# A graph network on one core: the first dense part in pairs of groups, and weights and edge masks set up by one joint program

**Profiler page.** The page is one execution under the profiler, slowest core; times in us unless marked ns, Lnnn a source line. Parts: engine busy times, 40 slices in busy tenths (PEclk is TensorE's granted clock), DMA queues, the critical chain, the costliest instruction groups (busy, mean ns, idle before and its releaser), DMA issues. The chain is left out here.

```text
span 2627.8 us, 42406 instructions
## 1 busy us (share of the span) xinstructions
PE 2131.8 (81%) x12041; PEld 1495.2 (57%) x12041; DVE 1878.1 (71%) x5169; ACT 1560.3 (59%) x3752; POOL 1568.2 (60%) x1289
## 2 busy tenths in 40 slices
...
GB/s 26 91 145 159 152 157 153 154 113 73 93 129 147 151 138 129 156 124 148 215 220 193 168 190 175 189 113 85 131 121 128 132 128 114 86 42 35 85 153 103
DMA packets 232922, 344.36 MB, mean 131 GB/s; under 512 B 68279, under 2 KB 86224, under 8 KB 232691
## 3 DMA queue, kind: packets, MB, share of 16 engines
...
## 5 line engine op out<-in xcount | busy, mean ns | idle before, releaser
L721 POOL TENSOR_TENSOR db_rs<-db_ve,half 128x4 f32<-128x4 f32 x98 | 129.7, 1324 | 510.7 <-DVE db_ve L788 510.4
L78 ACT ACTIVATE da_h<-da_x,da_nm,da_rs 128x128 f32<-128x128 f32 x784 | 322.4, 490 | 66.2 <-DVE da_nm L72 65.5
L482 POOL TENSOR_TENSOR da_rs<-da_ve,half 128x4 f32<-128x4 f32 x294 | 314.5, 1082 | 65.4 <-DVE da_ve L615 62.6
L99 PE MATMUL db_pa<-w,db_c1t 128*128 128x130 f32 x1568 | 235.6, 294 | 0.0
L412 DVE BATCH_NORM_STATS2 da_st<-da_x 128x6 f32<-128x256 f32 x588 | 223.1, 421 | 8.2 <-DMA da_x<-in_x_dram 5.9
L563 PE MATMUL da_p<-ident,da_h 128*128 128x128 f32 x1176 | 173.0, 286 | 63.1 <-DVE da_x L650 36.6
L768 PE MATMUL db_pa<-db_ht,w 128*128 128x512 f32 x392 | 205.2, 649 | 20.5 <-ACT db_ht L736 20.5
L99 PEld LDWEIGHTS db_pa<-w,db_c1t 128*128 128x128 f32 x1568 | 197.2, 196 | 24.6 <-issue 1.6
L516 ACT ACTIVATE da_ht<-da_p 128x512 f32<-128x512 f32 x294 | 168.4, 595 | 44.8 <-PE da_p L563 42.1
L563 PEld LDWEIGHTS da_p<-ident,da_h 128*128 128x128 f32 x1176 | 143.1, 148 | 81.4 <-DVE da_h L66 37.4
L2296 POOL DMA_INDIRECT src<-t,e_at x100 | 121.0, 1210 | 106.8 <-POOLq L401 71.0
...
## 6 DMA issues: line engine op xcount, KB each, us to landing
...
```

Of the source, the lines that this page charges most:

```text
L78: last = act.activation(out[:, j, :], x[:, j, :], ACT.Relu, bias=nm[:, j:j + 1], scale=rs[:, j:j + 1])
L99: last = pe.matmul(pa[:, j, 0:D + 2], ct[:, c, j, :], w.w4[:, c, :], start=False, stop=j % 2 == 1 and c == w.C3 - 1)
L482: pool.tensor_tensor(at(RS, u)[:, :], at(VE, u)[:, :], w.half[:, 0:TG], ALU.pow).then_inc(rstd_ready[k], 1)
L721: pool.tensor_tensor(at(RS, u)[:, :], at(VE, u)[:, :], w.half[:, 0:TG], ALU.pow).then_inc(rstd_ready, 1)
```

**Timings so far.**

| | us |
|---|---|
| median time of three runs | 2626.64 |
| the profiled execution's own time | 2629.5 |
| its span | 2627.8 |
| PE busy | 2131.8 (81%) |
| DVE busy | 1878.1 (71%) |
| POOL busy | 1568.2 (60%) |
| ACT busy | 1560.3 (59%) |
| L482 POOL, the power for 1/std, 294 times | 314.5 |
| L412 DVE, statistics of `da_x`, 588 times | 223.1 |

**Computes.**

```python
x = x + gat(h, W0, 4 heads)        # z: softmax over edges and self loop; 0.5 z + 0.7 z sigmoid(z)
x = x + relu([h, sum(edge_attr)] @ W1 + b1) @ W2 + b2
x = x + leaky_relu(((h + sum h[src]) / (1 + max(count, 1))) @ W.T + b)
x = x + (leaky(gat(leaky(gat(h, W1, 4 heads)), W2, 1 head)) + h)
```

**Patch.** In `dense_first` the loop runs over 49 pairs of groups. Every stage is placed twice in a pair (`a` and `b`), except the variance, the power on POOL and the shift, which are done once for a pair, 8 columns wide. Each pair has one set of small statistics tiles; there are three such sets, for five of one group before. Buffers for `x` and `x2` go from 4 to 5, for `x1` from 3 to 4. The tables of `dense_first`, `p0`, `q0` and `l01` in `PLAN` are new, and with them the order of the stages. In the set-up, weights and masks share one block: on each engine the masks' program runs up to its `yield`, then the weights' program, then the rest of the masks' (on VectorE and TensorE the selection loop). The arithmetic is the same.

```diff
-    NS, NH, NT, NQ = 4, 3, 2, 5
+    NS, NT, NQ = 5, 2, 3
+    pairs = groups // 2
-    X1, X3 = fl.sb("x1", [P, TG, D], 3), fl.sb("x3", [P, TG, D], 3)
+    X1, X3 = fl.sb("x1", [P, TG, D], 4), fl.sb("x3", [P, TG, D], 3)
-    small = norm_stages(fl, groups, range(3), NQ)
+    small = norm_stages(fl, 2 * TG, range(3), NQ)
...
-                past(pool, h_ready[k], u + 1 - NQ)
-                pool.tensor_tensor(at(RS, u)[:, :], at(VE, u)[:, :], w.half[:, 0:TG], ALU.pow).then_inc(rstd_ready[k], 1)
+                past(pool, h_ready[k], 2 * (u + 1 - NQ))
+                pool.tensor_tensor(at(RS, u)[:, :], at(VE, u)[:, :], w.half[:, :], ALU.pow).then_inc(rstd_ready[k], 1)
...
-                act.wait_ge(shift_ready[k], u + 1)
+                part = slice(TG * (u % 2), TG * (u % 2) + TG)
+                act.wait_ge(shift_ready[k], u // 2 + 1)
...
             def stage(u):
-                dve.wait_ge(bn_ready[k], u + 1)
+                dve.wait_ge(bn_ready[k], 2 * (u + 1))
                 past(dve, rstd_ready[k], u + 1 - NQ)
                 dve.tensor_scalar(at(VE, u)[:, :], moments(at(ST, u))[:, :, 2], 1.0 / D, EPS, ALU.mult, ALU.add)
...
-    "dense_first": (106.5, 11.08, {
...
+    "dense_first": (83.3, 23.75, {
...
+def halves(stage, name):
+
+    return [(lambda v, b=b: stage(2 * v + b), name + "ab"[b]) for b in range(2)]
...
+def set_up(nc, weights, edges):
+
+    def between(engine, eng):
+        parts = edges[engine](eng)
+        next(parts)
+        weights[engine](eng)
+        next(parts, None)
...
-        w = load_weights(nc, ctx, a)
-        e = load_edges(nc, ctx, w, a)
+        ph = Phase(nc, "mask")
+        e = edge_buffers(nc, ctx, a)
+        w = load_weights(nc, ctx, ph.ctx, a)
+        load_edges(nc, ph, e, w, a)
+        set_up(nc, w.programs, e.programs)
+        ph.end()
```

More of the change, by code:

```diff
@@ L105, with keep, kept, load_weights @@
     pass
-def load_weights(nc, ctx, a):
+def keep(programs, engine):
+    def kept(program):
+        programs[engine] = program
+    return kept
+def load_weights(nc, ctx, tmp, a):
     w = Net()
@@ L138, in load_weights @@
     w.half = sb("half", [P, 2 * TG])
[L139 to L252, removed]
@@ new lines, in load_weights @@
+    w2raw, b0, b1b, b4 = (tmp.enter_context(nc.sbuf_tensor(n, [P, D], F32)) for n in ("w2raw", "b0", "b1b", "b4"))
+    att = [tmp.enter_context(nc.sbuf_tensor(f"att{k}", [P, n], F32))
+           for k, n in enumerate((D, D, C3 * P, C3 * P, D, D))]
+    prod = tmp.enter_context(nc.sbuf_tensor("prod", [P, 8, C3 * P], F32))
+    w2t = tmp.enter_context(nc.psum_tensor("w2t", [P, D + 1], F32))
+    lpart = [tmp.enter_context(nc.sbuf_tensor(f"lpart{k}", [3, 1, D + 2], BF16)) for k in range(3)]
+    lpartf = [tmp.enter_context(nc.sbuf_tensor(f"lpartf{k}", [3, 1, D + 2], F32)) for k in range(3)]
@@ new lines, in load_weights @@
+    lrest = tmp.enter_context(nc.sbuf_tensor("lrest", [3, 1, D + 2], F32))
+    lsum = tmp.enter_context(nc.sbuf_tensor("lsum", [3, 1, D + 2], F32))
+    part = [tmp.enter_context(nc.sbuf_tensor(f"part{k}", [3, 3, D], BF16)) for k in range(3)]
+    partf = [tmp.enter_context(nc.sbuf_tensor(f"partf{k}", [3, 3, D], F32)) for k in range(3)]
+    rest = tmp.enter_context(nc.sbuf_tensor("rest", [3, 3, D], F32))
+    parts_sum = tmp.enter_context(nc.sbuf_tensor("parts_sum", [3, 3, D], F32))
+    part_step = tmp.enter_context(nc.semaphore("part_step"))
@@ new lines, in load_weights, with rows @@
+    loaded = tmp.enter_context(nc.semaphore("weights_loaded"))
+    ident_step = tmp.enter_context(nc.semaphore("ident_step"))
+    prod_ready = tmp.enter_context(nc.semaphore("prod_ready"))
+    w2_turned = tmp.enter_context(nc.semaphore("w2_turned"))
+    programs = {}
+    def rows(ap):
+        return ap.rearrange("(a n) -> a n", a=1).to_broadcast([P, ap.shape[0]])
+    loads = [
+        (w.w0[:, 0:D], a["L0_gnn_W"]), (w.w1x[:, :], a["L1_gnn_W1"][0:D, :]),
+        (w.w1e[:, :], a["L1_gnn_W1"][D:2 * D, :]), (w.w1b[:, :], a["L1_gnn_W2"]),
+        (w2raw[:, :], a["L2_gnn_W"]), (w.w3[:, 0:C3 * P], a["L3_gnn_W1"]),
+        (w.w4[:, :, 0:D], a["L3_gnn_W2"].rearrange("(c p) n -> p c n", p=P)),
+        (b0[:, :], rows(a["L0_gnn_bias"])), (w.b1[:, :], a["L1_gnn_b1"].rearrange("(p a) -> p a", a=1)),
+        (b1b[:, :], rows(a["L1_gnn_b2"])), (w.b2[:, :], rows(a["L2_gnn_b"])),
+        (b4[:, :], rows(a["L3_gnn_bias2"])),
+    ] + [(w.b3[:, c:c + 1], a["L3_gnn_bias1"][c * P:(c + 1) * P].rearrange("(p a) -> p a", a=1))
+         for c in range(C3)] + [
+        (t[:, :], rows(a[n].rearrange("h d -> (h d)"))) for t, n in zip(att, (
+            "L0_gnn_att_src", "L0_gnn_att_dst", "L3_gnn_att_src1", "L3_gnn_att_dst1",
+            "L3_gnn_att_src2", "L3_gnn_att_dst2"))]
@@ new lines, in _ @@
+    @keep(programs, "sync")
+    def _(sp):
+        for dst, src in loads:
+            sp.dma_start(dst, src).then_inc(loaded, 16)
+    @keep(programs, "gpsimd")
+    def _(pool):
+        pool.memset(w.half[:, :], -0.5)
+        pool.memset(w.ones[:, :], 1.0)
+        pool.memset(w.ident[:, :], 0.0).then_inc(ident_step, 1)
+        pool.wait_ge(ident_step, 1)
+        pool.affine_select(out=w.ident[:, :], in_=w.ident[:, :], compare_op=ALU.not_equal, fill=1.0,
+                           base=0, pattern=[[-1, P]], channel_multiplier=1).then_inc(ident_step, 1)
@@ new lines, in _, with link @@
+    @keep(programs, "tensor")
+    def _(pe):
+        pe.wait_ge(ident_step, 2)
+        pe.wait_ge(loaded, 16 * len(loads))
+        pe.transpose(w2t[:, 0:D], w2raw[:, :], w.ident[:, :]).then_inc(w2_turned, 1)
+    @keep(programs, "vector")
+    def _(dve):
+        dve.wait_ge(loaded, 16 * len(loads))
+        folds = [(w.w0[:, 0:D], att[0][:, :], H0, w.w0[:, D:D + H0]),
+                 (w.w0[:, 0:D], att[1][:, :], H0, w.w0[:, D + H0:D + 2 * H0]),
+                 (w.w3[:, 0:C3 * P], att[2][:, :], H3, w.w3[:, C3 * P:C3 * P + H3]),
+                 (w.w3[:, 0:C3 * P], att[3][:, :], H3, w.w3[:, C3 * P + H3:C3 * P + 2 * H3])]
+        for c in range(C3):
+            folds.append((w.w4[:, c, 0:D], att[4][:, :], 1, w.w4[:, c, D:D + 1]))
+            folds.append((w.w4[:, c, 0:D], att[5][:, :], 1, w.w4[:, c, D + 1:D + 2]))
+        for n, (weight, row, heads, out) in enumerate(folds):
+            width = weight.shape[1]
+            dve.tensor_tensor(prod[:, n, 0:width], weight, row, ALU.mult).then_inc(prod_ready, 1)
+        for n, (weight, row, heads, out) in enumerate(folds):
+            width = weight.shape[1]
+            dve.wait_ge(prod_ready, n + 1)
+            last = dve.tensor_reduce(out, prod[:, n, 0:width].rearrange("p (h d) -> p h d", h=heads), AX, ALU.add)
+        last.then_inc(prod_ready, 1)
+        dve.wait_ge(prod_ready, len(folds) + 1)
+        dve.wait_ge(w2_turned, 1)
+        dve.tensor_copy(w.w2[:, :], w2t[:, 0:D])
+        dve.tensor_scalar(w.w2h[:, :], w2t[:, 0:D], 0.5, None, ALU.mult)
+        chain = Chain(dve, part_step)
+        def link(ins):
+            chain.upto(chain.add(ins))
+        link(dve.memset(lrest[:, 0, D:D + 2], 0.0))
+        link(dve.tensor_copy(lrest[:, 0, 0:D], b4[0:3, :]))
+        for k in range(3):
+            link(dve.tensor_copy(lpart[k][:, :, :], lrest[:, :, :]))
+            link(dve.tensor_copy(lpartf[k][:, :, :], lpart[k][:, :, :]))
+            if k < 2:
+                link(dve.tensor_tensor(lrest[:, :, :], lrest[:, :, :], lpartf[k][:, :, :], ALU.subtract))
+        link(dve.tensor_scalar(lsum[:, :, :], lpartf[0][:, :, :], w.ident[0:3, 0:1], None, ALU.mult))
+        for k in (1, 2):
+            link(dve.scalar_tensor_tensor(out=lsum[:, :, :], in0=lpartf[k][:, :, :], scalar=w.ident[0:3, k:k + 1],
+                                          in1=lsum[:, :, :], op0=ALU.mult, op1=ALU.add))
+        dve.tensor_copy(w.b4_parts[:, :], lsum[:, 0, :])
+        dve.wait_ge(ident_step, 2)
+        for k, bias in enumerate((b0, b1b, w.b2)):
+            link(dve.tensor_copy(rest[:, k, :], bias[0:3, :]))
+        for k in range(3):
+            link(dve.tensor_copy(part[k][:, :, :], rest[:, :, :]))
+            link(dve.tensor_copy(partf[k][:, :, :], part[k][:, :, :]))
+            if k < 2:
+                link(dve.tensor_tensor(rest[:, :, :], rest[:, :, :], partf[k][:, :, :], ALU.subtract))
+        link(dve.tensor_scalar(parts_sum[:, :, :], partf[0][:, :, :], w.ident[0:3, 0:1], None, ALU.mult))
+        for k in (1, 2):
+            link(dve.scalar_tensor_tensor(out=parts_sum[:, :, :], in0=partf[k][:, :, :], scalar=w.ident[0:3, k:k + 1],
+                                          in1=parts_sum[:, :, :], op0=ALU.mult, op1=ALU.add))
+        dve.tensor_copy(w.bias_parts[:, :, :], parts_sum[:, :, :])
+        dve.memset(w.b0_parts[:, D:D + 2 * H0], 0.0)
+        dve.tensor_copy(w.b0_parts[:, 0:D], parts_sum[:, 0, :])
@@ L465, in store @@
             return stage
-        yield from paced(groups, plan, [
-            (load, "load"), (store(t2_dram, H[2], h_ready[2], h2_stored), "keep2"),
```

(190 more changed lines are left out.)

102 lines of the change are left out of this document (19 added, 83 removed), and 29 rows, old and new, of the table PLAN.

**Estimate beforehand.** VectorE was taken to bind until about 720 us, TensorE behind it. From 2626.6 us, 13 for the set-up and 15 for the pairs (about 15 early, 3 late, about 3 given back) came off: 2598.6, predicted 2599, range 2575 to 2637.

**Effect.** The kernel now needs 1.2% less time.

The changed kernel takes 2597.56 us (median of 6 runs, 2590.99 to 2609.48), the kernel before in the same comparison 2630.48 us (6 runs, 2625.63 to 2639.69). The ratio is 0.9878, with a 95% interval of 0.9852 to 0.9904: by it the change is 32 us faster (1.2%), between 25 and 39 us. The prediction said 2599 us. Where a gain against the kernel before is given in us here, it comes from such a ratio, which compares runs taken together; a difference of two medians from different comparisons can be off by some us (the kernel before had medians of 2624.42 to 2630.48 us).

What follows compares the result with a forecast made beforehand.

Steps and rivals of the forecast that it cites:

- The set-up: Before the selection loop: edge masks fit into VectorE's idle 15.95 us during weight loads; gain 13 us, all on the path.
- The 2 us taken off for later weight loads: In the set-up: 2 us subtracted from the 15.1 us gain, since four edge loads go out ahead of the weight loads.
- GpSimd loses half of its powers, off the path: Paired groups: GpSimd loses half of its 314.5 us of powers, with no gain in time counted for it.
- VectorE binds until about 720 us, so its 42 us are worth 15: Paired groups: halved variances and shifts save VectorE 42 us; some 24 fall due up to 720 us, about 15 count.
- The price: Up to about 720 us: TensorE lags VectorE by 5 us per 250, which leaves about 15 us of gain.
- Behind 720 us I count 3: Late part of the stage, where TensorE leads: VectorE's saving from the pairs is worth only 3 us.
- The feared other side, a worse order: New stage tables: 0.4 us lost per group over 98 groups, 39 us, giving 2653 us; chance of slower 0.13.

**Why the prediction was right in its total and wrong in its mechanism.**

**The total.** 2599 us was forecast and 2597.56 us measured: 32 us faster (1.2%) where 28 us were expected. The set-up gave 10.5 us of this. The rest, 19 us by the medians and 22 by the ratios, comes from the pairs, and its main cause is the work that the wider powers took off GpSimd: with each power written again as two of 4 columns, and all else as changed, the kernel took 2644.81 us, slower than the kernel before (2625.89 us beside it). The forecast had given GpSimd nothing and VectorE 15 us, so the total was hit by luck in this part.

**The set-up: right.** The forecast was that the edge masks fit into the time in which VectorE waits for the weight loads, 13 us in all. The main stage begins 13.7 us earlier (50.80 us for 64.49). With only the set-up changed it begins 13.5 us earlier, and the kernel took 2616.32 us against 2625.89, by the ratio 10.5 us less (7 to 14). The 2 us taken off for later weight loads were 1.06 us. Some 3 us of the earlier start are lost again in the stage.

**"GpSimd loses half of its powers, off the path": the step that failed.** It was wrong twice. The powers did not halve: one of 8 columns takes 1.67 us against 1.08 us for 4, so their sum fell from 314.5 to 243.3 us, by 71 us (GpSimd's busy total fell by 48, as its other instructions together took longer). And they are on the path: the split into two powers of 4 columns cost 47 us over the changed kernel (53 by the ratios), 28.5 us of them ahead of the sparse layers 0 and 1 and 15.6 us between these and the second dense part. A busy share of 85 to 88% had hidden it. In the kernel before, from 740 to 1040 us, GpSimd was busy 255.8 us and spent another 44.8 us in gaps ahead of its indirect transfers, most of them 0.3 us, in which the profile shows it waiting for nothing; together they fill the 300 us. From 110 to 500 us it waited 0.8 us for other engines, and with the powers split 1.7 us. The confirmation from the other side: in the kernel before, with one entry of the plan changed so that the 200 indirect transfers of the position table are spread over 50 groups for 40, the time fell from 2624.42 to 2602.63 us (ratio 0.9917, 22 us, between 15 and 29), and the matmuls from 740 to 1040 us rose from 1684 to 1855.

**"VectorE binds until about 720 us, so its 42 us are worth 15": not borne out.** Twice the width was free, as assumed (167 ns for 8 columns), and VectorE's busy time did fall by 41 us. But that number was met in part by luck: with variances and shifts split again VectorE has its old number of instructions and only 11 of the 41 us come back, so the other 30 came with the new order. The price has a slip too: 5 us in 250 over the 656 us up to 720 are 13, where 15 stands. And from 250 to 500 us it dropped from 97 to 91% busy, and TensorE issued 1468 matmuls against 1479: the early stretch went no faster. The kernel with the powers split has the relieved VectorE too (1841.3 us busy) and is 28 us slower than the one with the joint set-up alone, whose VectorE has 1878.8 us of work. With variances and shifts split again the kernel took 2597.85 us against 2597.56 (3 us more by the ratios, at most some 12). Busy shares of 95 and 97% side by side do not say which engine is waited for. The waits in the kernel before speak against VectorE alone: in the 390 us from 110 to 500 us ScalarE waited 7.1 us for it, TensorE and GpSimd 0.4 us each. What the other 30 us of VectorE would be worth by themselves no run shows.

**"Behind 720 us I count 3": wrong.** From the first step of the sparse layers 0 and 1, at about 700 us, to the second dense part it took 491.7 us before, 494.7 with only the set-up changed and 475.9 after the whole change. So the 19 us that the pairs brought all lie there. With the powers split it took 491.5 us: 15.6 of the 19 us hang on the wider powers. In this stretch GpSimd had five transfers of the position table in each dense group beside the powers.

**The feared other side, a worse order: real, and outweighed.** Pairs and new tables with the powers still 4 columns wide take 2644.81 us, and the same set-up with single groups and the old tables 2616.32 us. So pairing and its order cost about 28 us, all of it ahead of the sparse layers, and the wider powers bring 47. The difference is the 19 us that this part of the change gained; the forecast had 15 for it, by two errors that met. The forecast had priced this other side at 39 us and set nothing of GpSimd against it.

**What stays open.** What holds the early stretch after the change: GpSimd waited 0.8 us for others from 110 to 500 us before and waits 19.3 us after it (18.7 of them for VectorE before its gathers), TensorE is 95% busy, and the rate is that of before. And how the 28 us divide between pairs and order: moving a table of the sparse layers from one kernel to the other made the old kernel 32 us slower and the new one 100 us slower, which shows only that the tables belong together.
